# First expert weights as TensorE's stationary operand, from copies made by ScalarE, and a place of its own for the last chunk's rows of x

### What does this kernel compute?

```python
x = x + attention(layernorm(x))                 # x: 4 x 1024 x 256, f32; 16 heads, causal, ALiBi
# the expert layer on z = layernorm(x), 4096 rows of 256:
aff = z @ centroids.T                           # 8 experts
eid = argmax(aff, axis=-1)
alpha = sigmoid(sum(z * centroids[eid]))
zln = layernorm(z) * ln_g[eid] + ln_b[eid]
h = relu(zln @ w1[e] + b1[e])                   # 256 -> 1024, only for the row's own expert
out = x + (z + alpha * (h @ w2[e] + b2[e]))     # 1024 -> 256
```

### What does the change do?

`up` now takes a 128x128 block of first weights as the stationary operand and the 128 tokens' columns as the moving one, so its result comes out already turned; 16 products of 128 columns take the place of 4 of 512, and `turn_hidden`, the copies into `hs` and their semaphores are gone. ScalarE copies the expert's first weights (128x2048, f32) into one of three buffers, `first`, two tiles ahead. TensorE's order becomes `up(k)`, `turn_tokens(k + 1)`, `down(k)`. `gat` and `first` lie where rows and packed rows lay, so the clearing of `gat` waits for the last packing and the first copies for `packed_done`. The last chunk's rows of x go into half of `ao` and are loaded in the last attention group.

```diff
+        first, d0 = carve(d0, [UNROLL, DC * F])
...
+        def x_home(j):
+
+            return xr[:, j % 2] if j < CH - 1 else ao[:, 0, TC:]
...
             def load_rows(j):
 
-                after(sp, pk_s, j - 1)
-                sp.dma_start(xr[:, j % 2], x_rows[j * HALF:(j + 1) * HALF, :].rearrange("(t p) d -> p t d", p=P)
+                if j < CH - 1:
+                    after(sp, pk_s, j - 1)
+                else:
+                    sp.wait_ge(at_ready, 2 * (CH - 2))
+                sp.dma_start(x_home(j), x_rows[j * HALF:(j + 1) * HALF, :].rearrange("(t p) d -> p t d", p=P)
...
                 if n == NG - 1:
                     load_rows(CH - 2)
+                    load_rows(CH - 1)
...
             store_packed(CH - 3)
-            load_rows(CH - 1)
...
-            pool.wait_ge(pk_s, CH - 1)
+            pool.wait_ge(pk_s, CH)
             pool.memset(gat[:, :, :], 0.0).then_inc(gat_clear, 1)
...
+            def lay_first(k, u):
+
+                e = expert_of(k)
+                wait_apart(act, w_ready, e + 1)
+                act.copy(first[:, u], w_cols[:, bass.ds(e * EACH, DC * F)]).then_inc(first_s, 1)
 
             def tile(k, u, it):
+                left = TILES - 1 - k if isinstance(k, int) else TILES
                 e = expert_of(k)
 
                 act.wait_ge(gat_in[u], 16 * it + 16)
                 act.activation(alph[:, u, 0:1], gat[:, u, 2 * D:2 * D + 1], ACT.Exp, scale=-1.0).then_inc(alph_s, 1)
...
-            hidden(0)
+                hidden(k, e)
+                if left >= 2:
+                    lay_first(k + 2, (u + 2) % UNROLL)
+
+            act.wait_ge(packed_done, 1)
+            lay_first(0, 0)
+            lay_first(1, 1)
             tiles_of(act, tile)
...
-            def hidden(k):
+            def hidden(k, e):
                 dve.wait_ge(h_ready, 2 * k + 2)
-                dve.tensor_copy(hs[:, HALF:], ps[:, 2, :]).then_inc(h_dve, 1)
+                for b in range(4, FC):
+                    last = dve.tensor_scalar(hT[:, b], ps[:, 2, (b - 4) * P:(b - 3) * P],
+                                             tabT[:, bass.ds(e * FC + b, 1)], 0.0, ALU.add, ALU.max)
+                last.then_inc(ht_dve, 1)
...
             def up(k, u):
-                e = expert_of(k)
-                wait_apart(pe, w_ready, e + 1)
+
+                pe.wait_ge(first_s, k + 1)
                 pe.wait_ge(et_sb, k + 1)
-                for half in range(2):
+                for b in range(FC):
                     for c in range(DC):
-                        mm = pe.matmul(ps[:, 1 + half, :], eT[:, u, c],
-                                       w_cols[:, bass.ds(e * EACH + (c * F + half * HALF), HALF)],
+                        mm = pe.matmul(ps[:, 1 + b // 4, b % 4 * P:(b % 4 + 1) * P],
+                                       first[:, u, c * F + b * P:c * F + (b + 1) * P], eT[:, u, c],
                                        start=(c == 0), stop=(c == DC - 1))
-                    mm.then_inc(h_ready, 1)
...
             def tile(k, u, it):
                 left = TILES - 1 - k if isinstance(k, int) else TILES
-                turn_hidden(k)
+                e = expert_of(k)
+                up(k, u)
                 if left >= 1:
-                    up(k + 1, (u + 1) % UNROLL)
-                down(k, u, left, it)
+                    turn_tokens(k + 1, (u + 1) % UNROLL, it + 2 if u == UNROLL - 1 else it + 1)
+                down(k, u, e)
```

More of the change, by code:

```diff
@@ L324, in layer_kernel @@
         eT, d0 = carve(d0, [UNROLL, DC, P])
-        hs, d0 = carve(d0, [F])
         hT, d0 = carve(d0, [FC, P])
         yo, d0 = carve(d0, [UNROLL, 2 * D])
-        assert d0 <= gat_at
-        gat, d0 = carve(gat_at, [UNROLL, PK])
-        assert d0 <= pks_at
+        gat, d0 = carve(d0, [UNROLL, PK])
+        first, d0 = carve(d0, [UNROLL, DC * F])
         wqkv, _ = carve(pks_at, [3, DC, D])
@@ L415, in layer_kernel @@
         h_ready = sem("h_ready")
-        h_act, h_dve = sem("h_act"), sem("h_dve")
-        ht_ready = sem("ht_ready")
+        first_s = sem("first_s")
         ht_act, ht_dve = sem("ht_act"), sem("ht_dve")
@@ L464, in tiles_of @@
                 body(TILES - UNROLL + u, u, TILES // UNROLL - 1)
+        w_cols = weights.rearrange("p e f -> p (e f)")
+        EACH = DC * F + FC * D
         def y_rows(j):
             return ys if j < CH - 1 else ao[:, 0, 0:TC]
+        def x_home(j):
+            return xr[:, j % 2] if j < CH - 1 else ao[:, 0, TC:]
         def make_y(eng, j, rows=range(TC)):
@@ L478, in make_y @@
             for t in rows:
-                ins = eng.tensor_scalar(y_rows(j)[:, t], xr[:, f, t], mv[:, f, t, 0:1], rstd[:, f, t:t + 1],
+                ins = eng.tensor_scalar(y_rows(j)[:, t], x_home(j)[:, t], mv[:, f, t, 0:1], rstd[:, f, t:t + 1],
                                         ALU.subtract, ALU.mult)
@@ L495, in pack @@
                 else:
-                    ins = eng.tensor_scalar(pks[:, f, t, D:2 * D], xr[:, f, t], small[:, f, 4, t:t + 1],
+                    ins = eng.tensor_scalar(pks[:, f, t, D:2 * D], x_home(j)[:, t], small[:, f, 4, t:t + 1],
                                             small[:, f, 5, t:t + 1], ALU.mult, ALU.subtract)
@@ L1008, in pack_sum @@
                 for t in range(TC):
-                    last = act.activation(pks[:, f, t, D:2 * D], xr[:, f, t], ACT.Identity,
+                    last = act.activation(pks[:, f, t, D:2 * D], x_home(j)[:, t], ACT.Identity,
                                           scale=small[:, f, 4, t:t + 1], bias=small[:, f, 6, t:t + 1])
@@ L1030, in expert_of @@
                 return act.value_load(tile_tab[0:1, bass.ds(k, 1)], min_val=0, max_val=E - 1)
-            def hidden(k):
+            def hidden(k, e):
                 act.wait_ge(h_ready, 2 * k + 1)
-                act.copy(hs[:, 0:HALF], ps[:, 1, :]).then_inc(h_act, 1)
+                for b in range(4):
+                    last = act.activation(hT[:, b], ps[:, 1, b * P:(b + 1) * P], ACT.Relu,
+                                          bias=tabT[:, bass.ds(e * FC + b, 1)])
+                last.then_inc(ht_act, 1)
+            def lay_first(k, u):
+                e = expert_of(k)
+                wait_apart(act, w_ready, e + 1)
+                act.copy(first[:, u], w_cols[:, bass.ds(e * EACH, DC * F)]).then_inc(first_s, 1)
             def tile(k, u, it):
+                left = TILES - 1 - k if isinstance(k, int) else TILES
                 e = expert_of(k)
@@ L1151, in residual @@
                 dve.wait_ge(proj_ready, 2 * j + w + 1)
-                rows = xr[:, f, 2 * w:2 * w + 2].rearrange("p t d -> p (t d)")
+                rows = x_home(j)[:, 2 * w:2 * w + 2].rearrange("p t d -> p (t d)")
                 dve.tensor_tensor(rows, ps[:, RING_BANK["proj", j, w], :], rows, ALU.add).then_inc(x1_s, 1)
@@ L1158, in row_stats @@
                 for t in range(TC):
-                    last = dve.bn_stats(st6[:, f, t], xr[:, f, t])
+                    last = dve.bn_stats(st6[:, f, t], x_home(j)[:, t])
                 last.then_inc(stats_c, 1)
@@ L1310, in tile @@
                 e = expert_of(k)
[L1311 to L1315, removed]
+                hidden(k, e)
                 if left >= 1:
-                    hidden(k + 1)
-                if left >= 2:
-                    scale_shift(k + 2, (u + 2) % UNROLL)
+                    scale_shift(k + 1, (u + 1) % UNROLL)
                 dve.wait_ge(alph_s, k + 1)
@@ L1333, in _ @@
             scale_shift(0, 0)
-            hidden(0)
-            scale_shift(1, 1)
             tiles_of(dve, tile)
@@ L1694, in turn_tokens, with down @@
                 mm.then_inc(et_ready, 1)
-            w_cols = weights.rearrange("p e f -> p (e f)")
-            EACH = DC * F + FC * D
             def up(k, u):
-                e = expert_of(k)
-                wait_apart(pe, w_ready, e + 1)
+                pe.wait_ge(first_s, k + 1)
                 pe.wait_ge(et_sb, k + 1)
-                for half in range(2):
+                for b in range(FC):
                     for c in range(DC):
-                        mm = pe.matmul(ps[:, 1 + half, :], eT[:, u, c],
-                                       w_cols[:, bass.ds(e * EACH + (c * F + half * HALF), HALF)],
+                        mm = pe.matmul(ps[:, 1 + b // 4, b % 4 * P:(b % 4 + 1) * P],
+                                       first[:, u, c * F + b * P:c * F + (b + 1) * P], eT[:, u, c],
                                        start=(c == 0), stop=(c == DC - 1))
-                    mm.then_inc(h_ready, 1)
[L1710 to L1719, removed]
+                    if b % 4 == 3:
+                        mm.then_inc(h_ready, 1)
+            def down(k, u, e):
                 for half, s in ((0, ht_act), (1, ht_dve)):
                     pe.wait_ge(s, k + 1)
[L1722 to L1727, removed]
+                    for b in range(4 * half, 4 * half + 4):
```

(11 more changed lines are left out.)

### What does the profiler show before the change?

One profiled execution on the slowest core, in us unless ns is written; L12 is line 12 of the kernel. 1 busy time (PEld: TensorE's weight loads), 2 busy tenths in 40 slices (PEclk: granted clock), 3 DMA queues, 4 the chain that ended last, 5 costly groups with the idle time before them and its releaser, 6 DMA issues.

```text
span 1017.0 us, 18208 instructions
## 1 busy us (share of the span) xinstructions
PE 946.5 (93%) x5481; PEld 503.0 (49%) x5482; DVE 674.2 (66%) x2125; ACT 469.3 (46%) x869; POOL 447.3 (44%) x755
## 2 busy tenths in 40 slices
PE   5999899999999999999999999647999999999995
PEld 3655233333433444434444434434676667776674
DVE  4667888888888888888888882373444444444442
ACT  2443167666667567566665677331222222222221
POOL 4545123333267675775675858611222222222221
PEclk9999689999999999999999999958999999999998
DMA  6784655433555437515554247738111111111100
GB/s 223 177 253 143 107 65 65 61 45 52 58 66 78 81 34 127 65 38 91 64 80 84 31 82 289 188 86 289 47 47 37 42 52 50 46 38 33 44 22 1
DMA packets 68011, 88.52 MB, mean 87 GB/s; under 512 B 9900, under 2 KB 52255, under 8 KB 67747
## 3 DMA queue, kind: packets, MB, share of 16 engines
q1 hardware_dynamic: 62948, 75.04, 36.3%
q0 software_dynamic: 4992, 12.61, 4.1%
HBM read 63.88 MB, written 26.10 MB: 88 GB/s over the span
## 4 chain that ended last, share of the span: by engine, by line
PE 81%; DVE 12%; DMA 2%; issue 2%; ACT 1%; POOL 1%; DVEq 0%; POOLq 0%; ACTq 0%; SPq 0%
PE ps L1705 13%; PE ps L1723 13%; PE ps L1469 13%; PE ps L1397 12%; PE ps L1450 10%; PE ps L1342 8%; PE ps L1409 6%; DVE ps L1091 5%; PE ps L1426 3%; DVE mx L1094 3%; PE ps L1510 2%; DMA arena<-in_L_attn_x_dram 1%; DVE st L1159 1%; DVE arena L1153 1%; DVE mx L1091 1%
## 5 line engine op out<-in xcount | busy, mean ns | idle before, releaser
L979 ACT ACTIVATE arena<-ps 128x1024 f32<-128x1024 f32 (+3 forms) x384 | 296.0, 813 | 126.9 <-PE ps L1450 125.1
L1091 DVE CUSTOM_DVE_ANT_0 ps<-ps,maskF 128x512 f32<-128x512 f32 (+3 forms) x512 | 240.7, 515 | 39.9 <-PE ps L1397 36.2
L1397 PE MATMUL ps<-arena 99*128 99x512 bf16 (+3 forms) x768 | 234.0, 340 | 19.4 <-DVE mx L1091 10.4
L1450 PE MATMUL ps<-arena 102*128 102x512 bf16 (+3 forms) x768 | 190.3, 329 | 0.9 <-DVE mx L1091 0.7
L1094 DVE TENSOR_REDUCE mx<-ps 128x1 f32<-128x512 f32 x256 | 164.5, 686 | 27.9 <-PE ps L1397 26.0
L1397 PEld LDWEIGHTS ps<-arena 99*128 99x128 bf16 x768 | 73.6, 97 | 211.6 <-DVE mx L1091 87.7
L1469 PE MATMUL ps<-arena 128*32 128x512 f32 (+3 forms) x1536 | 163.6, 498 | 0.0
L788 POOL TENSOR_SCALAR_AFFINE_SELECT arena<-arena 128x512 f32<-128x512 f32 x128 | 81.7, 638 | 151.9 <-ACT arena L979 151.0
L1723 PE MATMUL ps<-arena 128*128 x624 | 147.3, 379 | 1.0 <-ACT arena L1044 1.0
L1705 PE MATMUL ps<-arena 128*128 x312 | 142.5, 600 | 1.5 <-DVE arena L1299 1.5
L851 POOL DMA_INDIRECT arena<-packed_tokens,ids x39 | 40.3, 1033 | 230.3 <-DVE arena L1330 215.7
(11 more groups left out here) (155 smaller groups left out, 910.8 us busy)
## 6 DMA issues: line engine op xcount, KB each, us to landing
arena<-qk_parts SPq DMA_DIRECT2D x192, 128.0 KB
arena<-in_L_ffn_w_dram SPq DMA_DIRECT2D x16, 1024.0 KB, 11.6
qk_parts<-arena SPq DMA_DIRECT2D x32, 384.0 KB, 2.5
packed_tokens<-arena SPq DMA_DIRECT2D x8, 1026.0 KB, 8.9
arena<-in_L_attn_x_dram SPq DMA_DIRECT2D x16, 512.0 KB, 5.3
arena<-mrows SPq DMA_DIRECT2D x96, 4.0 KB, 1.8
b2r<-in_L_ffn_b_dram SPq DMA_DIRECT2D x1, 1024.0 KB
arena<-packed_tokens,ids POOLq DMA_INDIRECT x39, 3.4
```

Of the source, the lines that this page charges most:

```text
L979: act.activation(probs[s % 3][:, 2 * p:2 * p + 2, c:], ps[:, 2 * p:2 * p + 2, c:], ACT.Exp).then_inc(exp_s, 1)
L1091: dve.tensor_tensor_reduce(src, src, maskF[:, HALF - w:], 1.0, LOW, ALU.add, ALU.max, dst).then_inc(max_s, 1)
L1397: pe.matmul(ps[:, score_bank(n, s, h), 0:chunk_cols(s)], q_aug[u][0:KS, t // 4, h, (t % 4) * P:(t % 4 + 1) * P], k_aug[u][0:KS, h, c * HAL ...
L1450: mm = pe.matmul(ps[:, h, c:], k_aug[u][0:KE, h, kt * P:(kt + 1) * P], q_aug[u][0:KE, half, h, c:], start=True, stop=not (s in DIAG and st ...
```

### What were the times without the change?

| what | value |
|---|---|
| time, median of 3 runs | 1017.57 us (1017.12 to 1017.71) |
| the profiled execution: its own time, and its span in the trace | 1018.83 us, 1017.0 us |
| busy share of the span | PE 93%, DVE 66%, ACT 46%, POOL 44% |
| PE busy and granted clock, 700 to 720 us | 20.00 of 20.00 us, clock 1.00 |
| PE busy and granted clock, 800 to 900 us | 100.00 of 100.00 us, clock 1.00 |
| ACT and DVE busy, 800 to 900 us | 24.31 and 46.16 us |
| PE busy and granted clock, 683.5 to 684.8 us | 1.04 of 1.30 us, clock 0.50 |
| PE busy and granted clock, 680 to 700 us | 11.32 of 20.00 us, clock 0.61 |
| tile stage, first `up` to end of last `down` | 691.8 to 1007.5 us |

### Did it help?

New time over old: 0.9683, so faster.

The changed kernel takes 985.11 us (median, 983.45 to 986.65) against 1017.35 us: a ratio of 0.9683, 95% interval 0.9663 to 0.9703, 32 us less. The traced execution spans 981.8 us and took 983.94 us, one of the shorter ones; so the two traces stand 35.2 us apart where the medians stand 32.2 us apart.

The account below looks back on a forecast made before the run. TensorE was taken to bound the expert stage. From 1017.6 us the prediction took 34 (tiles), 3 (x) and 3 (gaps), and added 1 (slow clock), giving 978.5 us, range 973 to 988 us.

Parts of the forecast that it names:

- TensorE bounds the stage: Expert stage: TensorE is busy without a gap at full clock; one tile is the sum of its pieces, 7.99 us.
- `up` takes 3.5 us, as now, so a tile gives 0.87 us and all tiles 34 us: Expert stage: 32 records at 0.109 us keep `up` at 3.5 us; without eight transposes a tile takes 7.1 us, 34 us less.
- The f32 loads hide behind the product before: `up` on TensorE: a 128x128 f32 load needs about 0.1 us at full clock and is hidden behind the preceding product.
- The way to the slower side: `up`: loads don't hide, each record takes 0.19 us, `up` 6.1 us, a tile 9.8 us, kernel about 1081 us; chance slower 0.06.
- ScalarE's copy is hidden: Expert stage: a copy of 2048 columns a tile, estimated 1.7 to 2.2 us, fits since ScalarE was busy 24 of 100 us.
- The clearing of the gathered rows' buffer and the first copies, both later than before, hide: Before the expert stage's first tile: late clearing and first copies hide behind the store and the gather.
- The last chunk's x, loaded into a place of its own, gives 3 us: Last chunk's addition, before the expert stage: it waited 4.34 us for x; some 3 us of that come out.
- Two gaps of TensorE close, 3 us, less 1 us for the slow first `up`: First and last tile: two TensorE gaps, about 3 us together, close; slow clock on the first `up` gives back about 1 us.

### Why was the prediction right in the direction and the bound, and 6.6 us too low in the time?

The main cause of the outcome (985.1 us against 1017.4 us before) is the removal of the eight transposes of the hidden rows from a TensorE that has no gap: 0.87 us a tile, 34 us in 39 tiles, of which the slower products of `up` take back 5 us. With eight transposes put back into every tile of the changed kernel, as work that feeds nothing, it took 1019.4 us, beside 1018.6 us of the kernel before.

- **TensorE bounds the stage.** Right. A tile was the sum of TensorE's pieces before (7.99 us) and is it after (7.25 us); the chain of waits has nothing else in it.
- **`up` takes 3.5 us, as now, so a tile gives 0.87 us and all tiles 34 us.** This is the main step that missed. `up` went from 3.44 to 3.57 us: 0.13 us a tile, 5.1 us in all, most of the 6.6 us between the forecast 978.5 and the measured 985.1 us. The tiles gave 39 x 0.74 = 28.9 us. The forecast took 0.109 us a record from the transposes, a rounded 3.5 us "as now", and then let the whole 0.87 us stand; already 32 x 0.109 - 3.44 = 0.05 us a tile was lost there, and the real records are 0.1116 us apart (3.57 / 32).
- **The f32 loads hide behind the product before.** Right in the size of a load (0.1 us forecast), but hardly anything is left to hide behind: load and product are about equally long at 128 columns, and with fewer columns the load sets the pace. With 64 moving columns in place of 128, `up` still took 3.52 us. A load takes 0.110 us by that run and a pair of load and product 0.112 us, so they overlap nearly whole. Moving 128 columns costs about 0.107 us and 64 about 0.054 us (an estimate from the old `up`: 0.43 us a record of 512); if loads and products stood one behind the other, 32 halved records would have saved about 1.7 us, not 0.05 us. The Trainium skill, "TensorE: Matmul & The Clock Gate", section "The mechanism", under "What overlaps and what doesn't", lets a load overlap running products only where the row groups differ; here all blocks fill all rows, and loads and products overlap, so the measurement decides against it for this stream.
- **The way to the slower side: each record waits the 0.19 us that a load's record lasts, and `up` takes 6.1 us.** It did not come. A load record does last 192 ns, but the next begins after 0.112 us; the duration of one record is not the pace of many.
- **ScalarE's copy is hidden.** Right: it takes 1.90 us (the forecast's estimate was 1.7 to 2.2 us), and with the copies cut to one column the kernel took 984.6 us, with the same 3.57 us of `up`.
- **The clearing of the gathered rows' buffer and the first copies, both later than before, hide.** Right: in the traces the last thing that the first `up` waited for was VectorE's scaled tokens, 1.19 us before and after.
- **The last chunk's x, loaded into a place of its own, gives 3 us.** Right in the mechanism: the addition's wait for x is gone. The size is less sure. The trace of the kernel before has a wait of 4.34 us, worth 3.1 us, but its execution was 1.5 us longer than the median; another trace with the old loads has 2.98 us, worth 1.7 us. By medians, this part gave 1.2 us when it was done alone in the old kernel, and 2.9 us as the difference between the changed kernel and the one without it, more than the 1.7 us of that one's trace. How the median gain comes to be so small in the old kernel stays open.
- **Two gaps of TensorE close, 3 us, less 1 us for the slow first `up`.** Both sizes were off and nearly cancel: 2 us were forecast and 2.6 us measured. TensorE was idle for only 1.5 us of its stage before (now for none); in the rest of the two stretches that the forecast took for gaps it was turning rows. The slow clock cost nothing in the traces: the first `up` took 5.65 us before and 5.33 us after. It did cost in others: in the trace of the kernel with the new expert stage but the old loading of x, the first `up` took 6.31 us.

With the measured parts the sum is 1017.4 - 28.9 (tiles) - 2.6 (ends of the stage) - 1.2 to 2.9 (x, by medians) = 983 to 985 us, 0 to 2 us under the measured median.

### What carries over to other kernels?

Where TensorE has no gap, a product that comes out already turned is worth the whole price of the transposes, even if it becomes many small products: 0.87 us less and 0.13 us more a tile here. Price small f32 products with a 128x128 load each by the pace of such a pair (0.112 us here), and work the small difference to the old product into the sum, since it is multiplied by the number of tiles. Before a wait of a few microseconds goes into the sum at the size that one trace shows, see where that trace's execution stands in its spread (here 1.1 to 1.5 us over the median) and what else the next step needs: 4.34 us of waiting were worth at most 3.1 us.

### What was not expected of the hardware?

- 32 pairs of a 128x128 f32 load and a 128-column record of a product go at 0.1116 us a pair, eight transposes of the same shape at 0.109 us each, and halving the columns brings a pair only to 0.110 us. Three bf16 pairs with blocks of the same shape and 8 to 24 columns took 0.07 us together.
- At granted clock 0.50 the 32 pairs with 64 columns took 7.06 us, 0.22 us each, and at 1.00 3.52 us: the pace of the loads follows TensorE's clock.
- The full clock came at different points of the first `up` in executions in which TensorE was busy from nearly the same time: 5.33 us for 32 records from 688.01 us on, 7.06 us from 688.56 us on (the second with 64 columns a record).
